# A DLRM tower on one core: the halves of the pair products moved apart, and the last turn's end in another order

## The chip, the cores and the metric

The kernel runs on one NeuronCore of a Trainium2 chip. The metric is the device time of one execution in microseconds (us). The engines are named as in the profile: PE (TensorE, the matrix products) with its weight loads PEld, DVE (VectorE), ACT (ScalarE), POOL (GpSimd, which here issues the gathers) and SP (which issues most other transfers).

## The reference

Each of 2048 rows has a dense vector and 26 vectors looked up in 26 tables, all of 128 numbers. The 351 products of every two of the 27 vectors are taken, and a perceptron of three layers follows (607 to 512 to 256 to 1):

```python
all_vecs = jnp.concatenate([dense_proj[:, None, :], sparse_embs], axis=1)   # (2048, 27, 128)
interactions = jnp.einsum('bnd,bmd->bnm', all_vecs, all_vecs)
rows, cols = np.triu_indices(27, k=1)
z = jnp.concatenate([dense_proj, interactions[:, rows, cols]], axis=1)
h = jnp.concatenate([z, r_dense_proj], axis=1)
h = jnp.maximum(h @ W_top1 + b_top1, 0.0)
h = jnp.maximum(h @ W_top2 + b_top2, 0.0)
y = h @ W_top3
```

## The kernel before

The rows are worked in eight turns (0 to 7) of two tiles of 128 rows. Every engine has an order written out by hand, and semaphores join them. PE's steps in a turn are these:

- M (`look_up`, L374 and L376): ten small tables lie on the chip, and a pair of them is looked up by products of the table with a 0/1 selection that DVE makes (L708): 32 or 40 products of 256 columns. The turns in `TURNS_WITHOUT_LAST` (0, 3, 5, 7) look up four pairs, the others five.
- T (`transpose_group`, L391): the other vectors are gathered from memory by 272 indirect transfers that POOL issues (L352), in groups of four vectors (and one of two in turns 0, 3, 5, 7); PE turns each group round and ACT copies it into `vecs` (L590). There are n groups a tile: T(0) to T(n-1) belong to the first tile of the turn, T(n) to T(2n-1) to the second. In the last turn DVE copies every other group of the second tile (L747).
- `gram` (L406): the products of the 27 vectors of a tile, in two halves of 128 short matrix instructions each (27 columns). DVE takes the result out by two transposes and a copy (`pick_products`, L759, L760, L763).
- X (`tile_pairs`, L416): three transposes bring the picked products into the layout of layer 1; ACT and DVE write them as a high and a low part (`keep_pairs`, L580, and `lower_pairs`, L715).
- Layer 1 (`layer1`) in two banks of 24 products each (6 on the dense vector, `layer1_dense`; 18 on the pairs, `layer1_pairs`), both through one PSUM bank `h1_ps`; ACT and DVE take a bank out (`relu1`, L599, and `lower_h1`, L727) before the next may start. `layer2` (24 products) and `layer3` follow; the layers of a turn run inside the next turn.

The results of M, T and X go through three PSUM banks in rotation, in the order of the list `USERS`: each waits until the user three places before has been copied out.

In turns 1 to 6 the part around the change reads, on PE:

```python
look_ups(turn)              # M, X of the turn before, T(0) to T(n-1), layer1(turn - 1, 0)
layer1(turn - 1, 1)
gram(turn, 0, 0)
transpose_group(turn, n); transpose_group(turn, n + 1)
gram(turn, 0, 1)
...                         # T(n + 2) to T(2n - 1)
look_up(turn + 1, 0)
gram(turn, 1, 0)
layer2(turn - 1)
gram(turn, 1, 1)
tile_pairs(turn, 0)
layer3(turn - 1)
```

The last turn takes its first tile's products out and through X before it turns the second tile's groups round, and it ends with `gram(7, 1, 1)`, X, `layer1_pairs(7, 0)`, `layer1(7, 1)`, `layer2(7)` and `layer3(7)`, each with its wait for ACT and DVE.

## Time and profile before

| | |
|---|---|
| median of three runs | 395.78 us (390.14 to 397.18) |
| the profiled execution, its own time | 395.07 us |
| its span, first to last instruction | 393.3 us |
| busy: PE, DVE, POOL, ACT | 86%, 66%, 67%, 29% |
| mean granted clock of TensorE | 0.965 of 2.4 GHz |

The span is what the trace shows; the execution's own time is longer by what lies around the span. Times in the rows are counted from the span's start. A granted clock of 1.00 is 2.4 GHz, 0.50 is 1.2 GHz. A wait in square brackets is the idle time of that engine just before the instruction, and behind the arrow stands what ended it; "issue" means that nothing the profile shows was waited for.

### The profile page before, as it was taken

To read this page: it belongs to the slowest core of one execution; us is meant where nothing else is said; L and a number is where in the kernel's file an instruction comes from. 1 tells how busy PE (TensorE), PEld (TensorE's weight loads), DVE (VectorE), ACT (ScalarE), POOL (GpSimd) and SP (SyncE) were. 2 spreads that over 40 slices of the span, in tenths; PEclk is the share of its full clock that TensorE was granted. 3 is DMA by queue.
4 is the path that set the end of the run, shared out by engine and by line. 5 is a ranking of instruction groups with operands and counts; after the bars stand their busy time and mean duration, and the time that the engine had idled before them with its cause. 6 is when DMAs were issued, how large, how long until landed. Compare 5 with 4: busy or idle time off the path is not lost.

```text
span 393.3 us, 13708 instructions
## 1 busy us (share of the span) xinstructions
PE 339.2 (86%) x6272; PEld 313.7 (80%) x6272; DVE 257.8 (66%) x256; ACT 112.6 (29%) x191; POOL 265.0 (67%) x280
## 2 busy tenths in 40 slices
PE   0666897799799999998999988999999989998656
PEld 0656787698789988987989987897989978987555
DVE  4798759995749934981669844982589644922320
ACT  2324263313123330342142231333132222332111
POOL 5878777777777777777777777777777777740000
PEclk9996789999999999999899999999999989999969
DMA  7999952332433343224223243324323142210000
GB/s 185 249 248 233 207 154 76 74 80 70 106 80 85 77 122 83 67 62 116 69 77 100 62 119 80 81 55 115 89 55 106 52 120 58 55 40 3 5 0 3
DMA packets 18080, 36.55 MB, mean 93 GB/s; under 512 B 5638, under 2 KB 7310, under 8 KB 18022
## 3 DMA queue, kind: packets, MB, share of 16 engines
q0 software_dynamic: 8704, 17.84, 18.4%
q1 hardware_dynamic: 9302, 17.82, 17.8%
q8 instruction: 50, 0.82, 0.9%
q14 instruction: 8, 0.07, 0.1%
q10 hardware_dynamic: 16, 0.01, 0.0%
HBM read 35.64 MB, written 0.01 MB: 91 GB/s over the span
## 4 chain that ended last, share of the span: by engine, by line
PE 74%; DVE 9%; DMA 6%; issue 5%; ACT 4%; SPq 1%; ACTq 0%; DVEq 0%
PE vec_ps L374 18%; PE vec_ps L376 16%; PE gram_ps L406 12%; PE h_ps L422 7%; PE vec_ps L391 6%; PE h_ps L423 6%; PE h_ps L424 6%; DMA table_raw<-tbl 5%; DVE select L708 4%; PE h_ps L470 2%; ACT vecs L574 1%; PE vec_ps L416 1%; ACT vecs L590 1%; DMA ids<-ids_matrix 1%; DVE gram_b L759 1%
## 5 line engine op out<-in xcount | busy, mean ns | idle before, releaser
L352 POOL DMA_INDIRECT rows<-tbl,index x272 | 264.1, 971 | 84.3 <-issue 81.1
L708 DVE TENSOR_TENSOR select<-ids,row_ps 125x1024 fp32r<-125x1024 int32 (+1 forms) x144 | 178.3, 1303 | 7.7 <-DMA ids<-ids_matrix 3.9
L374 PE MATMUL vec_ps<-select,table_hi 125*128 125x256 f32 x624 | 162.6, 299 | 21.1 <-DVE table_lo L696 13.4
L376 PE MATMUL vec_ps<-select,table_lo 125*128 125x256 f32 x624 | 158.2, 291 | 1.5 <-issue 1.5
L374 PEld LDWEIGHTS vec_ps<-select,table_hi 125*128 125x128 f32 x624 | 123.9, 199 | 26.6 <-issue 21.0
L376 PEld LDWEIGHTS vec_ps<-select,table_lo 125*128 125x128 f32 x624 | 124.8, 200 | 2.8 <-issue 2.8
L406 PE MATMUL gram_ps<-vecs 128*27 128x27 f32 x4096 | 54.0, 194 | 13.0 <-issue 8.1
L406 PEld LDWEIGHTS gram_ps<-vecs 128*27 128x27 f32 x4096 | 44.5, 105 | 23.3 <-issue 15.5
L759 DVE STREAM_TRANSPOSE gram_b<-gram_ps 128x864 f32<-128x864 f32 x16 | 17.3, 1083 | 65.2 <-PE gram_ps L406 65.2
L574 ACT COPY vecs<-vec_ps 128x512 f32<-128x512 f32 x36 | 29.2, 812 | 100.7 <-PE vec_ps L376 100.7
L590 ACT COPY vecs<-vec_ps 128x512 f32<-128x512 f32 (+1 forms) x69 | 42.6, 653 | 32.2 <-PE vec_ps L391 32.2
L391 PE MATMUL vec_ps<-ident,rows 128*128 128x128 f32 x272 | 40.6, 286 | 5.3 <-DVE pairs_lo L715 2.0
L727 DVE SCALAR_TENSOR_TENSOR h_lo<-h_ps,h_hi 128x512 fp32r<-128x512 f32 x16 | 11.1, 691 | 41.3 <-ACT h_hi L599 38.6
L391 PEld LDWEIGHTS vec_ps<-ident,rows 128*128 128x128 f32 x272 | 31.8, 145 | 7.1 <-issue 6.7
L422 PE MATMUL h_ps<-pairs_lo,w1p_hi 118*128 118x256 f32 x96 | 28.0, 292 | 1.3 <-DVE pairs_lo L715 1.3
L423 PE MATMUL h_ps<-pairs_hi,w1p_lo 118*128 118x256 f32 x96 | 27.9, 291 | 0.0
L424 PE MATMUL h_ps<-pairs_hi,w1p_hi 118*128 118x256 f32 x96 | 27.8, 290 | 0.0
L606 ACT ACTIVATE h_t<-h_ps,cols 128x256 f32<-128x256 f32 x16 | 6.7, 470 | 58.6 <-PE h_ps L424 58.6
L599 ACT ACTIVATE h_hi<-h_ps 128x512 fp32r<-128x512 f32 x16 | 9.6, 598 | 40.4 <-PE h_ps L424 40.4
L422 PEld LDWEIGHTS h_ps<-pairs_lo,w1p_hi 118*128 118x128 f32 x96 | 18.9, 197 | 1.5 <-ACT pairs_hi L580 1.5
L422 PE MATMUL h_ps<-h_lo,w_hi 128*128 128x256 f32 x64 | 18.7, 292 | 0.3 <-issue 0.2
L424 PEld LDWEIGHTS h_ps<-pairs_hi,w1p_hi 118*128 118x128 f32 x96 | 19.0, 198 | 0.0
(47 smaller groups left out, 257.1 us busy)
## 6 DMA issues: line engine op xcount, KB each, us to landing
ids<-ids_matrix SPq DMA_DIRECT2D x36, 240.0 KB
rows<-tbl,index POOLq DMA_INDIRECT x272
table_raw<-tbl SPq DMA_DIRECT2D x6, 480.0 KB
table_raw<-tbl SPq DMA_DIRECT2D x4, 600.0 KB
dense_t<-dense_by_dim SPq DMA_DIRECT2D x8, 128.0 KB
w1p<-w_pairs SPq DMA_DIRECT2D x1, 672.0 KB
ids<-ids_matrix SPq DMA_DIRECT2D x36, 10.0 KB
w2s<-w SPq DMA_DIRECT2D x1, 512.0 KB
```

The lines of the kernel that those rows point to most:

```text
L352: nc.gpsimd.indirect_dma_start(out=rows[r][:, v * D:(v + 1) * D], out_offset=None, in_=gather_tables[v][:, :], in_offset=bass.IndirectOffs ...
L374: nc.tensor.matmul(half, table_hi[m][:, c, :], chosen, start=c == 0 and i == 0, stop=False, skip_group_check=True)
L376: last = nc.tensor.matmul(half, table_lo[m][:, c, :], chosen, start=False, stop=c == STEPS[group] - 1, skip_group_check=True)
L391: last = nc.tensor.transpose(bank_of("T", turn, k)[:, i * P:(i + 1) * P], rows[r][:, v * D:(v + 1) * D], ident[:, :])
L406: last = nc.tensor.matmul(gram_ps[q * Q:q * Q + NV, j * PITCH:j * PITCH + NV], mine, mine, start=True, stop=True)
L422: nc.tensor.matmul(out, w_hi, x_lo, start=start, stop=False, skip_group_check=True)
L423: nc.tensor.matmul(out, w_lo, x_hi, start=False, stop=False, skip_group_check=True)
L424: return nc.tensor.matmul(out, w_hi, x_hi, start=False, stop=stop, skip_group_check=True)
L574: nc.scalar.copy(vecs[:, :, :, at:at + 2].rearrange("p u b m -> p (u b) m"), bank_of("M", turn, group)[:, :].rearrange("p (m b) -> p b m", ...
L590: nc.scalar.copy(vecs[:, u, :, place_of(group)], bank_of("T", turn, k)[:, 0:len(group) * P].rearrange("p (v b) -> p b v", b=P)).then_inc(k ...
L708: nc.vector.tensor_tensor(select[:, k % SELECT_RING, 0:half, :], ids[slot][:, i:i + 1, :].broadcast_to([KV, half, UB]), numbers, ALU.is_eq ...
L759: nc.vector.transpose(gram_b[:, 0:NV * PITCH], src[:, 0:NV, :])
```

## The change

In turns 1 to 6 the second bank of layer 1 (24 products) goes between the two halves of the first tile's products, with T(n) and T(n+1) ahead of the first half; X goes between `layer2` and the second half of the second tile's products. ACT's order follows. In the last turn the second tile's groups are turned round before anything is done with the first tile's products, layer 1's second bank has a PSUM bank of its own (`row_ps`, which held the numbers for the selections until the last selection was made), its dense part is done early, and 30 products whose result is not used (`keep_running`) stand around the last X. The bank order `USERS` of the last turn and the orders of ACT and DVE follow.

```diff
--- before.py
+++ after.py
@@ -167,6 +167,10 @@
 
         h1_ps = pb("h1_ps", [P, 2, UB])
         row_ps = pb("row_ps", [P, 512])
+
+        def h1_bank(turn, bank):
+            return row_ps[:, :].rearrange("p (o b) -> p o b", b=UB) if turn == TURNS - 1 and bank == 1 else h1_ps[:, :, :]
+
         h2_ps = pb("h2_ps", [P, C2, UB])
 
         index_in = sem("index_in")
@@ -224,7 +228,7 @@
             if turn < TURNS - 1:
                 USERS += [("T", turn, k) for k in range(n, 2 * n)] + [("M", turn + 1, 0), ("X", turn, 0)]
             else:
-                USERS += [("X", turn, 0)] + [("T", turn, k) for k in range(n, 2 * n)] + [("X", turn, 1)]
+                USERS += [("T", turn, k) for k in range(n, 2 * n)] + [("X", turn, 0), ("X", turn, 1)]
 
         def bank_of(kind, turn, n):
             return vec_ps[USERS.index((kind, turn, n)) % 3]
@@ -427,12 +431,14 @@
                 if bank == 0:
                     pe.wait_ge(dense_high, turn + 1)
                     pe.wait_ge(dense_low, turn + 1)
-                if turn > 0 or bank > 0:
+                if turn == TURNS - 1 and bank == 1:
+                    pe.wait_ge(selected, made_by(TURNS, 0, 0, 0))
+                elif turn > 0 or bank > 0:
                     pe.wait_ge(h1_high, turn * BANKS1 + bank)
                     pe.wait_ge(h1_low, turn * BANKS1 + bank)
                 for o in (2 * bank, 2 * bank + 1):
                     rows_o = slice(o * P, (o + 1) * P)
-                    products(h1_ps[:, o % 2, :], w1s_hi[:, rows_o], w1s_lo[:, rows_o], dense_hi[:, :], dense_lo[:, :],
+                    products(h1_bank(turn, bank)[:, o % 2, :], w1s_hi[:, rows_o], w1s_lo[:, rows_o], dense_hi[:, :], dense_lo[:, :],
                              o % 2 == 0, False)
 
             def layer1(turn, bank):
@@ -446,7 +452,7 @@
                 for o in (2 * bank, 2 * bank + 1):
                     rows_o = slice(o * P, (o + 1) * P)
                     for c in range(NC):
-                        last = products(h1_ps[:, o % 2, :], w1p_hi[:, c, rows_o], w1p_lo[:, c, rows_o],
+                        last = products(h1_bank(turn, bank)[:, o % 2, :], w1p_hi[:, c, rows_o], w1p_lo[:, c, rows_o],
                                         pairs_hi[:, c, :], pairs_lo[:, c, :], False, c == NC - 1)
                 last.then_inc(h1_made, 1)
 
@@ -463,6 +469,11 @@
                                             h1_lo[:, c, :], c == 0 and o == 0, c == C1 - 1)
                         if bank == BANKS1 - 1:
                             last.then_inc(h2_made, 1)
+
+            def keep_running(n):
+
+                for _ in range(n):
+                    nc.tensor.matmul(h2_ps[:, 0, :], w2_hi[:, 0, 0:P], h1_hi[:, 0, :], start=True, stop=True)
 
             def layer3(turn):
                 pe.wait_ge(h2_kept, (turn + 1) * C2)
@@ -508,19 +519,19 @@
                     pe.wait_ge(weights_hi, 3)
                     pe.wait_ge(weights_lo, 3)
                 look_ups(turn)
-                layer1(turn - 1, 1)
                 n = len(groups_in(turn))
-                gram(turn, 0, 0)
                 transpose_group(turn, n)
                 transpose_group(turn, n + 1)
+                gram(turn, 0, 0)
+                layer1(turn - 1, 1)
                 gram(turn, 0, 1)
                 for k in range(n + 2, 2 * n):
                     transpose_group(turn, k)
                 look_up(turn + 1, 0)
                 gram(turn, 1, 0)
                 layer2(turn - 1)
+                tile_pairs(turn, 0)
                 gram(turn, 1, 1)
-                tile_pairs(turn, 0)
                 layer3(turn - 1)
 
             turn = TURNS - 1
@@ -530,16 +541,20 @@
             gram(turn, 0, 0)
             layer2(turn - 1)
             gram(turn, 0, 1)
-            layer3(turn - 1)
-            tile_pairs(turn, 0)
             for k in range(n, 2 * n):
                 transpose_group(turn, k)
+            layer3(turn - 1)
             gram(turn, 1, 0)
             layer1_dense(turn, 0)
+            layer1_dense(turn, 1)
+            tile_pairs(turn, 0)
             gram(turn, 1, 1)
+            pe.wait_ge(y_kept, turn)
+            keep_running(20)
             tile_pairs(turn, 1)
+            keep_running(10)
             layer1_pairs(turn, 0)
-            layer1(turn, 1)
+            layer1_pairs(turn, 1)
             layer2(turn)
             layer3(turn)
 
@@ -596,7 +611,7 @@
                     act.wait_ge(h2_made, turn * C2)
                 act.wait_ge(h1_made, turn * BANKS1 + bank + 1)
                 two = slice(2 * bank, 2 * bank + 2)
-                nc.scalar.activation(h1_hi[:, two, :], h1_ps[:, :, :], ACT.Relu).then_inc(h1_high, 1)
+                nc.scalar.activation(h1_hi[:, two, :], h1_bank(turn, bank), ACT.Relu).then_inc(h1_high, 1)
 
             def relu2(turn):
                 if turn > 0:
@@ -648,14 +663,16 @@
             for turn in range(1, TURNS - 1):
                 keep_look_ups(turn)
                 n = len(groups_in(turn))
+                keep_group(turn, n)
+                keep_group(turn, n + 1)
                 relu1(turn - 1, 1)
                 raise_dense(turn)
-                for k in range(n, 2 * n):
+                for k in range(n + 2, 2 * n):
                     keep_group(turn, k)
                 relu2(turn - 1)
+                keep_pairs(turn, 0)
                 keep_dense(turn + 1)
                 keep_looked_up(turn + 1, 0)
-                keep_pairs(turn, 0)
                 give_y(turn - 1)
 
             turn = TURNS - 1
@@ -664,10 +681,10 @@
             relu1(turn - 1, 1)
             raise_dense(turn)
             relu2(turn - 1)
+            for k in range(n, 2 * n):
+                keep_group(turn, k)
             give_y(turn - 1)
             keep_pairs(turn, 0)
-            for k in range(n, 2 * n):
-                keep_group(turn, k)
             keep_pairs(turn, 1)
             relu1(turn, 0)
             relu1(turn, 1)
@@ -724,7 +741,7 @@
             def lower_h1(turn, bank):
                 two = slice(2 * bank, 2 * bank + 2)
                 dve.wait_ge(h1_high, turn * BANKS1 + bank + 1)
-                nc.vector.scalar_tensor_tensor(h1_lo[:, two, :], h1_ps[:, :, :], 0.0, h1_hi[:, two, :].bitcast(fp32),
+                nc.vector.scalar_tensor_tensor(h1_lo[:, two, :], h1_bank(turn, bank), 0.0, h1_hi[:, two, :].bitcast(fp32),
                                                ALU.max, ALU.subtract).then_inc(h1_low, 1)
 
             def sum_weights():
@@ -812,11 +829,11 @@
 
             turn = TURNS - 1
             n = len(groups_in(turn))
-            pick_products(turn, 0)
-            lower_pairs(turn, 0)
             for k in range(n, 2 * n):
                 keep_group(turn, k)
+            pick_products(turn, 0)
             pick_products(turn, 1)
+            lower_pairs(turn, 0)
             lower_pairs(turn, 1)
             lower_h1(turn, 0)
             lower_h1(turn, 1)
```

## Rows read from the trace of the kernel before

**Rows 1.** The page: engines, instruction queue, chain by engine, costliest groups.

```profile
PE 339.2 (86%) x6272; PEld 313.7 (80%) x6272; DVE 257.8 (66%) x256; ACT 112.6 (29%) x191; POOL 265.0 (67%) x280
...
q8 instruction: 50, 0.82, 0.9%
...
PE 74%; DVE 9%; DMA 6%; issue 5%; ACT 4%; SPq 1%; ACTq 0%; DVEq 0%
...
L406 PE MATMUL gram_ps<-vecs 128*27 128x27 f32 x4096 | 54.0, 194 | 13.0 <-issue 8.1
```

**Rows 2.** Timeline: start and us of gathers and of transposes that read them.

```profile
94.16 0.94 POOL L352 DMA_INDIRECT rows<-tbl,index  x1 [0.30 <-issue]
...
99.08 1.09 PE L391 MATMUL vec_ps<-ident,rows 128*128 128x128 f32 x8
...
349.13 0.94 POOL L352 DMA_INDIRECT rows<-tbl,index  x1 [0.30 <-issue]
```

**Rows 3.** Timeline of PE: what follows idle stretches ended by issue.

```profile
98.11 1.04 PE L406 MATMUL gram_ps<-vecs 128*27 128x27 f32 x94 [0.47 <-issue]
...
144.83 0.30 PE L406 MATMUL gram_ps<-vecs 128*27 128x27 f32 x13 [0.70 <-issue]
...
186.00 0.36 PE L406 MATMUL gram_ps<-vecs 128*27 128x27 f32 x21 [1.34 <-issue]
...
231.14 1.02 PE L406 MATMUL gram_ps<-vecs 128*27 128x27 f32 x70 [0.97 <-issue]
...
272.41 1.43 PE L406 MATMUL gram_ps<-vecs 128*27 128x27 f32 x79 [0.32 <-issue]
...
319.46 1.63 PE L391 MATMUL vec_ps<-ident,rows 128*128 128x128 f32 x8 [1.56 <-issue]
...
357.56 0.28 PE L422 MATMUL h_ps<-h_lo,w_hi 128*128 128x256 f32 x1 [0.18 <-issue]
...
372.03 0.70 PE L406 MATMUL gram_ps<-vecs 128*27 128x27 f32 x60 [0.99 <-issue]
```

**Rows 4.** Windows: instructions (x) on each engine between the ends of two stalls.

```profile
244.99:319.46 74.47, 70.49 (x1259) 65.16 (x1258) 53.18 (x53) 22.57 (x41) 56.19 (x61) 1.00 0.33 85
```

**Rows 5.** Timeline of PE, one half of the products of a tile.

```profile
313.27 1.83 PE L406 MATMUL gram_ps<-vecs 128*27 128x27 f32 x128
```

**Rows 6.** Windows with granted clock (PEclk): turns 3, 6 and the last.

```profile
187.93:190.20 2.27, 2.27 (x12) 2.27 (x11) 0.93 (x3) 1.00 (x2) 1.86 (x2) 0.51 0.22 58
...
320.72:323.36 2.64, 2.64 (x14) 2.64 (x13) 0.43 (x1) 0.88 (x2) 2.03 (x3) 0.52 0.27 65
...
360.60:369.40 8.80, 6.15 (x282) 4.73 (x281) 4.65 (x7) 3.01 (x6) 0.00 (x0) 1.00 0.01 2
```

**Rows 7.** Timeline of PE, turn 3 (turn 5 has the same row at 265.68).

```profile
177.13 0.36 PE L422 MATMUL h_ps<-dense_lo,w1s_hi 128*128 128x256 f32 x1 [0.91 <-DVE h_lo L727]
```

**Rows 8.** Windows, the last turn's end in six stages.

```profile
361.95:368.13 6.18, 3.55 (x24) 2.37 (x23) 4.54 (x7) 2.17 (x4) 0.00 (x0) 1.00 0.01 3
...
368.13:372.79 4.66, 3.59 (x262) 3.21 (x262) 0.01 (x1) 0.00 (x0) 0.00 (x0) 1.00 0.01 4
...
372.79:377.42 4.63, 0.99 (x3) 0.69 (x4) 2.88 (x4) 0.48 (x1) 0.00 (x0) 0.68 0.01 4
...
377.42:381.55 4.13, 4.09 (x18) 3.90 (x18) 0.00 (x0) 0.00 (x0) 0.00 (x0) 0.53 0.00 0
...
381.55:383.07 1.52, 0.00 (x0) 0.01 (x1) 0.69 (x1) 0.60 (x1) 0.00 (x0) 1.00 0.00 0
...
383.07:386.18 3.11, 3.09 (x26) 3.11 (x27) 0.00 (x0) 0.00 (x0) 0.00 (x0) 1.00 0.00 0
```

**Rows 9.** Timeline of DVE in the last turn.

```profile
365.87 0.68 DVE L747 COPY vecs<-vec_ps 128x512 f32<-128x512 f32 x1
...
372.79 1.08 DVE L759 STREAM_TRANSPOSE gram_b<-gram_ps 128x864 f32<-128x864 f32 x1 [4.74 <-PE gram_ps L406]
...
373.79 0.57 DVE L760 STREAM_TRANSPOSE gram_b<-gram_ps 128x416 f32<-128x416 f32 x1
```

## The prediction

> **What bounds the kernel now.** I read the page first: PE is busy for 86% of the span and carries 74% of the chain that ended last; POOL and DVE are busy for two thirds [rows 1]. The gathers are the first suspect for a second bound, since POOL issues one every 1.25 us without a pause. They are ahead of PE: turn 1's last gather is issued at 95.10 and its group is turned round in the second half of the eight transposes that start at 99.08; the very last is issued at 350.07, while the last turn's groups are turned round after 361.95 [rows 2, 8]. So PE's own order sets the time, and the question is where PE idles or runs slowly. The timeline of PE shows three kinds of lost time.
>
> First, stretches in which PE waits for nothing the profile names, inside or at the end of a half of the products, where no semaphore is waited for: 0.47, 0.70, 1.34, 0.97, 0.32 and 1.56 us in turns 1 to 6, each in the first tile's second half, and 0.99 in the last turn [rows 3]. The windows between two of them tell what they are. From the end of one stall (244.99) to the end of another (319.46) PE and PEld ran 2517 instructions; ten equal blocks would have 252 each [rows 4]. The page's queue for instructions moved 50 packets [rows 1], and 12544 PE instructions in 50 packets are 251 each. I read the stalls as the next block of instructions not yet there. A half of the products is 256 instructions in 1.83 us [rows 5], so a block filled with them is used up fastest. A stalled block's price is its content plus its stall. In turn 4 the stall stands 58 pairs (weight load and product) into the second half, so its block of 126 pairs held 58, the eight transposes and 60 of the first half: 118 at 0.0143 us and about 1.0 for the transposes are 2.7, with the stall 3.7 us. The same sum gives 3.2, 3.4, 4.05 and 3.0 in turns 1, 2, 3 and 5, and turn 6, whose block is the whole second half, 1.8 + 1.56 = 3.4. A block shorter than 3.0 to 4.1 us stalls for the difference.
>
> Second, the clock. It was granted at half (1.2 GHz) at the first look-up after the products in turns 3 and 6, and at layer 1 of the last turn [rows 6, 8]; before each fall PE had run only short products and transposes or idled since its last long row of 256-column products.
>
> Third, waits for ACT and DVE: 0.91 us ahead of layer 1's second bank in turns 3 and 5 [rows 7], and the stages of the last turn's end [rows 8].
>
> **The change part by part.** *Instruction blocks.* No instruction is added or removed in turns 1 to 6, so the block ends stay at the same pairs of the second half (34, 115, 107, 58, 49 and 128 pairs in [rows 3]); what changes is what lies before them. The 24 products of layer 1 at 0.12 us (26 in 3.11 [rows 8]) replace the transposes. Turn 4's block becomes 58 short pairs, 24 products, 44 short pairs: 102 x 0.0143 + 2.9 = 4.4 us, over every price found, so the 0.97 goes; likewise 0.47 and 0.32 in turns 1 and 5. Turn 2's holds only 11 of the products: 1.64 + 1.3 = 3.0 against 3.4, so 0.3 of 0.70 goes. Turn 3's holds 19: 3.85 against 4.05, so 1.14 of 1.34 goes. Turn 6's is still the whole half; its stall stays (0 gained) or goes (1.56) if its block is asked for early, while PE works off the slow products, and I take half, 0.8. Gained: 0.47 + 0.3 + 1.14 + 0.97 + 0.32 + 0.8 = 4.0. Against it, the block before has its end in layer 1 in turns 2 and 3 and holds 116 and 124 short pairs. By the price this could stall for up to 0.5 and 1.8 us; the nearest row is the last turn, where such a half behind 24 products was followed by 0.18 only, at 357.56 [rows 3]. I take 0.5 for the two together. Net 3.5, with ends at 0 (the stalls move) and at about 8.7: all 8.1 us of issue in the products [rows 1] less the last turn's 0.99 counted below, and turn 6's 1.56. X in front of the second tile's second half adds three transposes to that block; I count nothing for it (0 to 0.4), as what follows it, layer 3, waits for results long made.
>
> *Clock in turns 3 and 6.* With layer 1 between the halves, PE goes from it through one half and the transposes to the look-up, instead of two halves. 12 products took 2.27 us and would take 1.44 at 0.12; 14 took 2.64 and would take 1.68; turn 6's eight transposes took 1.63 against 1.09 in turn 1 [rows 2, 3, 6]. Together 2.3, and 0.3 for turn 3's transposes, an estimate: 2.6. Ends 0 and 2.9.
>
> *The wait of 0.91 us* in turns 3 and 5 is now covered by T(n), T(n+1) and the first half (some 2.8 us). The new neighbours wait for ACT's copies of the groups before: T(n) for one made long ago, the first half for T(n-1), up to 0.1. Gained 1.6; if that cover failed, 0. In turns 1 to 6 `relu1` of the second bank now queues on ACT behind the copies of T(n) and T(n+1), and DVE's `lower_h1` and the picking behind it; the second half (1.83 us) hides the 1.3 these take. `keep_pairs` goes ahead of `keep_dense` on ACT; its X is half a product-half earlier, so nothing waits. SP and POOL have nothing moved past them.
>
> *The last turn*, stage by stage [rows 8]. Stage 1 (6.18: first tile picked, X, groups turned round). Now the groups come first: the first of DVE's transposes 0.55, DVE's copies 0.68 + 0.68 + about 0.5 for the group of two, and then, because the next products need the first tile's taken out, its two transposes 1.08 + 0.57 [rows 9]: 4.06, with 0.1 for hops 4.15. Gained 2.0. Stage 2 (4.66: half, 6 products, half): six more products 0.72 and X about 0.41 come in; the block that stalled (0.99) now holds nine slow instructions more, 1.1 us, and I leave 0.1 of the stall: 4.9. Lost 0.2. Stage 3 (4.63: picking, X, its two parts): X at the full clock 0.45 instead of 0.99 gains 0.45, if the clock holds. The 20 unused products are 2.4 us beside DVE's 2.4 of picking, the ten 1.2 beside 1.2 of ACT and DVE: 0, or up to 0.4 lost where they run over. Moving `lower_pairs(7, 0)` behind the second picking costs 0 (X and ACT's part cover its 0.56) to 0.1. Stage 4 (18 products at half clock, 4.13): 2.16 at 0.12, gained 1.97. Stage 5 (1.52: bank 0 taken out): the second bank needs no wait, gained 1.52. Stage 6 (3.11): its 6 dense products are already done, gained 0.95. Layer 2 and what follows stay. Sum 2.0 - 0.2 + 0.45 + 1.97 + 1.52 + 0.95 = 6.7.
>
> Sum of all: 3.5 + 2.6 + 1.6 + 6.7 = 14.4. Against the profiled execution's own 395.07 (span 393.3, the rest unchanged): 380.7 us. That execution lies 0.7 under the median of the three runs, 395.78, well inside their 390.14 to 397.18.
>
> **A page against the rows.** The Trainium skill, page "Runtime: NRT & Kernel Launch", section "Instruction fetch mechanics", gives blocks of 16 KiB or 256 instructions, near the 252 of this trace, but says that fetching is hidden behind the issue of instructions. By that rule the stalls would be something else and spreading the products would gain nothing: rival B. The trace speaks against it: ten blocks fit between two stalls.
>
> **The rivals.** *B: the stalls only move*, and with them the clock falls stay. For: turns 2, 3 and 6 still have a block of nearly nothing but short pairs. Against: the 0.18 above. Then only 1.6 + 6.7 is gained: 386.8 us.
>
> *C: the clock falls before the unused products.* The last turn now goes through a half, the transposes, an idle stretch and a half before layer 1's dense part. At half clock 12 products cost 1.1 more, X 0.5, and the 20 unused ones 4.2 instead of 2.4, which holds up X by 1.8: 3.4, so 384.1. Against: the 8.8 us from 360.60 to 369.40 held just such work, and 1.00 was granted [rows 6]. The Trainium skill, page "TensorE: Matmul & The Clock Gate", section "Part 4: PE-mode transpose", says that transposes do not count as a busy engine; by that rule C is what happens. In that stretch they and the short products were all there was but for layer 3, and the clock stayed.
>
> *D: the stalls go nearly whole* (8.7 instead of 3.5): 375.5 us.
>
> *E, the slow side: the clock falls twice a turn.* Layer 1 between the halves leaves two stretches of short products and transposes a turn where there was one. If each dropped the clock, at 1.3 us a fall (2.6 for two), 12 falls would cost 15.6, while 3.5 + 1.6 + 6.7 = 11.8 is gained: 398.9. It decides from ten falls on. Against: four of the six longer stretches of before saw none.
>
> **How the numbers follow.** Forecast 0.55, B 0.20, C 0.12, D 0.10, E 0.03. About 2% is what a measurement of this kernel can tell from no change, which is 387.9 against the median. B lies so near it that I split it: faster 0.55 + 0.12 + 0.10 + 0.10 = 0.87, same 0.10, slower 0.03. The range goes from D, with its bound, to B, with a microsecond of the runs' spread: 375 to 388.
>
> **What would show it.** In turns 1, 4 and 5 no idle stretch by issue in the first tile's second half; turn 6's stall at 0 to 1.6. A granted clock of 1.00 from the start-up to the end. No wait ahead of layer 1's second bank in turns 3 and 5. At the end: the second tile's first half some 4.2 us after the first tile's second half ended, layer 1's 36 pair products in one row of some 4.3 us. A granted clock of 0.50 within the last 30 us, or stalls by issue of 5 us or more in turns 1 to 6, would prove a step wrong.

## The result, and the profile after

The changed kernel takes 381.25 us (median of ten runs, 379.75 to 385.69) where the kernel before took 394.53 beside it (ten runs, 390.14 to 397.37): the ratio is 0.9715, with a 95% interval of 0.9662 to 0.9767. The ratios, here and in the table, leave out the slow runs, those more than 1.5% above the fastest of their kernel, while the medians are of all runs; by the ratio the gain is some 11.2 us. The forecast was 380.7 with a range of 375 to 388. The execution that was profiled took 384.29 us, with a span of 382.5, so the two profiled executions differ by 10.8 us and the medians by 13.3. The section on the reasons comes back to that.

The page after, with the lines that answer to [rows 1]:

```profile
PE 336.6 (88%) x6302; PEld 310.9 (81%) x6302; DVE 257.4 (67%) x256; ACT 112.2 (29%) x191; POOL 265.7 (69%) x280
...
q8 instruction: 50, 0.82, 0.9%
...
PE 74%; POOL 10%; issue 6%; DVE 4%; ACT 3%; DMA 2%; ACTq 0%; DVEq 0%
...
L410 PE MATMUL gram_ps<-vecs 128*27 128x27 f32 x4096 | 54.3, 193 | 10.4 <-issue 4.5
```

PE has 30 instructions more (the unused products) and is busy 2.6 us less, since it ran at the full clock for longer. Idle time by issue in the pair products fell from 8.1 to 4.5 us. DVE's share of the chain fell from 9% to 4% and POOL's rose to 10%; most of this is the start-up, where the chain now runs through the gathers up to 57 us instead of a table's transfer and DVE's selections, and behind it no gather stands in the chain. In the last turn PE's waits for DVE fell from 8.2 to 2.1 us.

The timeline of PE after, at the idle stretches by issue behind the start-up (the answer to [rows 3]):

```profile
108.28 0.26 PE L410 MATMUL gram_ps<-vecs 128*27 128x27 f32 x9 [0.37 <-issue]
...
113.77 0.48 PE L410 MATMUL gram_ps<-vecs 128*27 128x27 f32 x36 [0.40 <-issue]
...
142.62 0.28 PE L428 MATMUL h_ps<-pairs_hi,w1p_hi 118*128 118x256 f32 x1 [0.33 <-issue]
...
146.62 0.30 PE L410 MATMUL gram_ps<-vecs 128*27 128x27 f32 x13 [0.68 <-issue]
...
153.11 0.36 PE L410 MATMUL gram_ps<-vecs 128*27 128x27 f32 x24 [0.42 <-issue]
...
179.15 0.41 PE L395 MATMUL vec_ps<-ident,rows 128*128 128x128 f32 x2 [0.30 <-ACT vecs L605]
...
183.03 0.39 PE L426 MATMUL h_ps<-dense_lo,w1s_hi 128*128 128x256 f32 x1 [0.97 <-issue]
...
244.48 0.28 PE L410 MATMUL gram_ps<-vecs 128*27 128x27 f32 x11 [1.03 <-issue]
...
283.72 0.37 PE L410 MATMUL gram_ps<-vecs 128*27 128x27 f32 x24 [0.16 <-issue]
...
316.38 1.09 PE L395 MATMUL vec_ps<-ident,rows 128*128 128x128 f32 x8 [0.78 <-issue]
...
353.22 0.28 PE L426 MATMUL h_ps<-h_lo,w_hi 128*128 128x256 f32 x1 [0.73 <-issue]
...
361.85 1.26 PE L410 MATMUL gram_ps<-vecs 128*27 128x27 f32 x128 [1.15 <-DVE gram_b L777]
```

The stalls in the first tile's second half are gone in turns 1, 3, 4 and 5. Turn 2 has 0.68 where it had 0.70, turn 6 has 0.78 where it had 1.56, and turn 3 has a new one of 0.97 inside layer 1. The wait of 0.91 ahead of layer 1 [rows 7] became 0.30 ahead of a transpose (179.15; the same at 264.62). The second tile of turn 4 still stalls, for 1.03. Idle time by issue in turns 1 to 6 adds up to 5.1 us, just over the 5 us that the forecast had named as a sign of a wrong step.

Windows (length, then busy time of PE, PEld, DVE, ACT and POOL, granted clock, DMA share, GB/s) over turns 2 to 6 and the last turn, each from its first look-up product on. Before:

```profile
114.16:333.87 219.71, 208.13 (x3940) 193.53 (x3939) 150.30 (x149) 62.07 (x114) 166.35 (x176) 0.98 0.33 84
333.87:393.27 59.40, 46.30 (x814) 42.27 (x813) 22.75 (x28) 13.21 (x27) 12.27 (x13) 0.94 0.07 18
```

After; the last five rows are the end, split so as to answer to [rows 8] (groups turned round; last tile's products; picking and X; layer 1; what follows):

```profile
115.01:328.98 213.97, 205.55 (x3939) 190.45 (x3939) 149.93 (x148) 61.30 (x114) 161.86 (x172) 1.00 0.33 85
328.98:382.05 53.07, 47.52 (x844) 43.92 (x843) 23.33 (x29) 13.45 (x27) 16.45 (x18) 1.00 0.10 25
...
357.37:361.85 4.48, 3.33 (x30) 2.21 (x24) 3.42 (x6) 1.68 (x3) 0.00 (x0) 1.00 0.01 4
361.85:366.43 4.58, 4.56 (x271) 4.22 (x271) 0.69 (x1) 0.48 (x1) 0.00 (x0) 1.00 0.01 4
366.43:370.86 4.43, 4.36 (x41) 4.05 (x34) 3.40 (x5) 0.48 (x1) 0.00 (x0) 1.00 0.02 4
370.86:375.23 4.37, 4.37 (x37) 4.37 (x37) 0.69 (x1) 0.60 (x1) 0.00 (x0) 1.00 0.01 4
375.23:382.48 7.25, 4.27 (x30) 3.12 (x28) 0.69 (x1) 1.80 (x4) 0.00 (x0) 0.97 0.01 1
```

The clock was at 1.00 from turn 2 to the end of PE's work (it fell at 382.05, behind PE's last product). The span splits into the time up to turn 2's first product (114.16 before, 115.01 after), turns 2 to 6 (219.7 and 214.0) and the last turn (59.4 and 53.5). Nothing was gained ahead of turn 2, 5.7 us in turns 2 to 6 and 5.9 in the last turn.

### The profile page after: what moved, and what is told of

Read it like the earlier page. It is cut to its first block, busy times and chain, and to the rows that moved or that the text cites. A ratio compares the mean times of both kernels' runs of the same rounds, so it can differ in the third digit from the quotient of the medians.

```text
span 382.5 us, 13767 instructions
## 1 busy us (share of the span) xinstructions
PE 336.6 (88%) x6302; PEld 310.9 (81%) x6302; DVE 257.4 (67%) x256; ACT 112.2 (29%) x191; POOL 265.7 (69%) x280
## 4 chain that ended last, share of the span: by engine, by line
PE 74%; POOL 10%; issue 6%; DVE 4%; ACT 3%; DMA 2%; ACTq 0%; DVEq 0%
PE vec_ps L378 18%; PE vec_ps L380 16%; PE gram_ps L410 12%; POOL rows L356 10%; PE h_ps L426 7%; PE h_ps L428 6%; PE h_ps L427 6%; PE vec_ps L395 6%; PE h_ps L481 2%; ACT vecs L589 1%; DVE select L725 1%; DMA rows<-tbl,index 1%; PE h_ps L476 1%; DVE table_lo L713 1%; PE vec_ps L420 1%
## 5 line engine op out<-in xcount | busy, mean ns | idle before, releaser
L378 PE MATMUL vec_ps<-select,table_hi 125*128 125x256 f32 x624 | 160.8, 297 | 20.4 <-DVE table_lo L713 12.9
L378 PEld LDWEIGHTS vec_ps<-select,table_hi 125*128 125x128 f32 x624 | 122.0, 195 | 26.7 <-issue 21.0
L380 PEld LDWEIGHTS vec_ps<-select,table_lo 125*128 125x128 f32 x624 | 123.1, 197 | 0.6 <-issue 0.6
L395 PE MATMUL vec_ps<-ident,rows 128*128 128x128 f32 x272 | 39.0, 276 | 8.7 <-DMA rows<-tbl,index 3.5
L395 PEld LDWEIGHTS vec_ps<-ident,rows 128*128 128x128 f32 x272 | 30.2, 140 | 12.2 <-issue 7.6
L428 PE MATMUL h_ps<-pairs_hi,w1p_hi 118*128 118x256 f32 x90 | 25.4, 282 | 0.3 <-issue 0.3
L426 PE MATMUL h_ps<-pairs_lo,w1p_hi 118*128 118x256 f32 x90 | 25.5, 283 | 0.1
L427 PE MATMUL h_ps<-pairs_hi,w1p_lo 118*128 118x256 f32 x90 | 25.4, 282 | 0.0
L428 PE MATMUL h_ps<-h_hi,w_hi 128*128 128x256 f32 x64 | 18.0, 282 | 0.0
L427 PE MATMUL h_ps<-h_hi,w_lo 128*128 128x256 f32 x64 | 18.0, 282 | 0.0
```

Source lines behind the costliest of these rows:

```text
L378: nc.tensor.matmul(half, table_hi[m][:, c, :], chosen, start=c == 0 and i == 0, stop=False, skip_group_check=True)
L380: last = nc.tensor.matmul(half, table_lo[m][:, c, :], chosen, start=False, stop=c == STEPS[group] - 1, skip_group_check=True)
L395: last = nc.tensor.transpose(bank_of("T", turn, k)[:, i * P:(i + 1) * P], rows[r][:, v * D:(v + 1) * D], ident[:, :])
L426: nc.tensor.matmul(out, w_hi, x_lo, start=start, stop=False, skip_group_check=True)
L427: nc.tensor.matmul(out, w_lo, x_hi, start=False, stop=False, skip_group_check=True)
L428: return nc.tensor.matmul(out, w_hi, x_hi, start=False, stop=stop, skip_group_check=True)
```

## The experiments

Theory: the change gains by three separate things, layer 1 between the halves (stalls, clock and one wait in turns 1 to 6), the clock held by the unused products, and the last turn's order with its second bank. Rivals: the stalls only move; the clock stays up without the unused products; X's new place or the second bank does nothing. The table has all runs. Its last three columns split the span of the profiled execution as above. In the expectations "end" is the last turn from its first product on, called there the start of its second half or of its second look-up, and "middle" is what lies before it, from the start named there.

| run | median us (runs) | ratio to before, 95% | to turn 2 | turns 2 to 6 | last turn |
|---|---|---|---|---|---|
| before | 394.53 (10) | | 114.2 | 219.7 | 59.4 |
| after | 381.25 (10) | 0.9715 [0.9662, 0.9767] | 115.0 | 214.0 | 53.5 |
| e1_turns | 391.9 (4) | too few runs | 114.3 | 212.5 | 62.3 |
| e2_end | 385.69 (4) | 0.9798 [0.9722, 0.9873] | 113.4 | 216.1 | 53.6 |
| e3_no_dummies | 383.83 (4) | 0.9751 [0.9676, 0.9826] | 113.4 | 212.2 | 55.4 |
| e4_shift_before | 393.77 (10) | 1.0013 [0.9963, 1.0063] | 115.4 | 213.8 | 61.9 |
| e5_dummies_only | 390.6 (5) | 0.9898 [0.977, 1.0025] | 115.8 | 219.0 | 58.1 |
| e6_turns_dummies | 385.1 (4) | 0.9819 [0.9727, 0.9911] | 112.3 | 212.5 | 58.2 |
| e7_after_shift | 382.45 (4) | 0.9749 [0.9658, 0.984] | 114.1 | 212.8 | 54.0 |
| e8_one_bank | 384.65 (4) | 0.9797 [0.9699, 0.9895] | 114.1 | 212.9 | 56.2 |
| e9_quarters | 383.12 (4) | 0.9684 [0.9614, 0.9753] | 112.0 | 215.2 | 53.6 |
| e10_x_only | 392.98 (10) | 0.9954 [0.9909, 0.9998] | 113.4 | 217.7 | 62.2 |
| e11_layer1_only | 390.94 (10) | 0.9925 [0.9888, 0.9961] | 112.9 | 212.6 | 60.3 |
| e12_x_back | 383.76 (6) | 0.9737 [0.9687, 0.9787] | 113.2 | 213.7 | 54.1 |

Before, measured again beside each group of variants, had a median of 393.73 for e1 to e4, 395.11 for e5 to e8, 394.18 for e9 to e11 and 394.66 for e12. The intervals of most variants overlap with that of after, so what a variant says of one part of the change rests mainly on the stages of its profile, one execution each.

**e1_turns: only the orders of turns 1 to 6.** To the kernel before, this alone (ACT's `keep_group` and `keep_pairs` follow as in the change):

```diff
-                layer1(turn - 1, 1)
                 n = len(groups_in(turn))
-                gram(turn, 0, 0)
                 transpose_group(turn, n)
                 transpose_group(turn, n + 1)
+                gram(turn, 0, 0)
+                layer1(turn - 1, 1)
...
-                gram(turn, 1, 1)
                 tile_pairs(turn, 0)
+                gram(turn, 1, 1)
```

> Only the orders of turns 1 to 6 are changed (layer 1 between the halves, X ahead of the last half, ACT's order); the last turn is that of before. My theory (instruction blocks that come late, plus the clock and the wait of 0.91 us): the stretch from turn 1's first long look-up to the last turn's is shorter by 8.3 us, as it is between the traces of before and after (270.5 to 262.2), so about 386 us; the idle stretches by issue stand at the same pairs as in the trace of after. Rival 1, only the clock and the wait count: 2.6 + 1.6 = 4.2 us, 390. Rival 2, the turns are hidden behind the gathers and all came from the last turn: 394.5.

Measured: 391.9 (386.97 to 394.1), by the median a miss by 6; one of the four runs came within 1 us of the expectation. Turns 2 to 6 took 212.5, as short as was hoped, but the last turn, whose code is before's, took 62.3 instead of 59.4. The windows of this run tell why:

```profile
114.28:326.80 212.52, 205.08 (x3939) 190.40 (x3938) 149.88 (x148) 61.12 (x113) 160.71 (x171) 1.00 0.33 85
326.80:389.08 62.28, 48.91 (x814) 44.87 (x813) 23.57 (x29) 13.74 (x27) 15.92 (x17) 0.89 0.08 21
368.79:382.44 13.65, 10.83 (x49) 10.28 (x50) 1.25 (x2) 1.49 (x3) 0.00 (x0) 0.50 0.00 0
```

From the last X on PE ran at half clock for 13.65 us, through layer 1 and into layer 2; in the profile of before the clock was down in X and the first bank of layer 1 only [rows 8]. What the middle gained the end partly gave back.

**e2_end: only the last turn changed**, turns 1 to 6 as before.

> Only the last turn is changed (groups first, second bank, unused products); turns 1 to 6 are those of before. My theory: the end is shorter by the 5.9 us that the two traces show from the last turn's second look-up on (59.4 to 53.5), against 6.7 forecast: about 388.5 us. Rival: the two parts are not independent, the clock falls in turn 6 as before and carries into the end: less than 4 us, 391 or more.

Measured: 385.69 (384.95 to 386.07), 2.8 better than expected. The last turn takes 53.6, that of the whole change, at a granted clock of 1.00; so the end doesn't need the new turns. The middle took 216.1 in this run although its order is before's: the clock fell nowhere in turns 2 to 6, and the stalls stood at before's places (turn 3's behind 107 pairs, for 1.02).

**e3_no_dummies: the change without the 30 unused products.**

```diff
-            pe.wait_ge(y_kept, turn)
-            keep_running(20)
             tile_pairs(turn, 1)
-            keep_running(10)
```

> The changed kernel without its 30 unused products. My theory: PE then runs only three transposes between the last half and layer 1's pair products, the granted clock falls to 0.5 there as it did before the change, and some 20 to 30 products run at 0.21 us instead of 0.12: 2 to 3 us more, less 0.3 for the overrun of the unused ones: about 383.5 us. Rival: the denser order alone holds the clock, the unused products only cost their overrun: about 381.0.

Measured: 383.83 (382.84 to 384.26), as expected. The last turn takes 55.4 instead of 53.5. Windows of its end, and its waits in the timeline:

```profile
362.00:368.00 6.00, 2.11 (x133) 1.72 (x133) 3.34 (x5) 0.96 (x2) 0.00 (x0) 1.00 0.01 3
368.00:371.60 3.60, 3.60 (x18) 3.60 (x19) 0.00 (x0) 0.00 (x0) 0.00 (x0) 0.53 0.00 0
371.60:380.00 8.40, 6.45 (x48) 5.30 (x46) 1.38 (x2) 2.40 (x5) 0.00 (x0) 1.00 0.00 1
...
366.07 0.59 PE L420 MATMUL vec_ps<-ident,pairs_b 128*117 128x128 f32 x3 [2.46 <-DVE pairs_b L777]
367.91 0.38 PE L426 MATMUL h_ps<-pairs_lo,w1p_hi 118*128 118x256 f32 x1 [1.25 <-DVE pairs_lo L729]
```

PE idled for 2.46 and 1.25 us around X, and layer 1 then began at half clock: 18 products in 3.6 us. From the start of X to layer 1 this run took 367.91 - 366.07 = 1.84 us, and after, with ten products between, 370.86 - 369.02 = 1.84 as well: these ten lie wholly in waits that are there anyway. The twenty ahead of X took 2.59 us (366.43 to 369.02), where this run waited 2.46, so they held X up by about 0.13.

**e4_shift_before: before, with ten tiny products (40 instructions) at the start.**

```diff
+            for _ in range(10):
+                nc.tensor.matmul(h2_ps[0:NV, 0, 0:NV], ident[:, 0:NV], ident[:, 0:NV], start=True, stop=True)
             look_up(0, 0)
```

> The kernel before with ten tiny matrix products (40 instructions, 27 columns, result not used) in PE's order at the very start, where PE idles for 10 us. If the stalls are late blocks of instructions, every block ends 40 instructions, 20 pairs, earlier: the stalls in the first tile's second half move from pairs 34, 115, 107, 58, 49 and 128 to 14, 95, 87, 38, 29 and 108, and the last turn's from 68 to 48. Their sum changes by what the shifted blocks hold, here 1 to 3 us less, about 392.5 us. Rival: the stalls belong to the place in the work (a transfer, a port): they stay at the same pairs and the time stays at 394.5.

Measured: 393.77 (391.88 to 398.89), no change. The timeline of PE in turn 3 and in the last turn:

```profile
184.08 1.15 PE L406 MATMUL gram_ps<-vecs 128*27 128x27 f32 x87
185.99 0.54 PE L406 MATMUL gram_ps<-vecs 128*27 128x27 f32 x41 [0.76 <-issue]
...
365.99 0.60 PE L406 MATMUL gram_ps<-vecs 128*27 128x27 f32 x48
367.81 0.87 PE L406 MATMUL gram_ps<-vecs 128*27 128x27 f32 x80 [1.22 <-issue]
```

Before, these stalls came behind 128 - 21 = 107 and 128 - 60 = 68 pairs [rows 3]; now behind 87 and 48. Forty instructions, twenty pairs of weight load and product, moved each by twenty pairs, hundreds of microseconds later. The places are fixed by the count of PE's instructions. Windows from the span's start into turn 2's stall, of before, of after and of this run, say the same: each holds 1983 of PE's products.

```profile
0.00:144.80 144.80, 114.40 (x1983) 106.33 (x1984) 109.04 (x104) 46.55 (x69) 109.70 (x116) 0.95 0.55 135
...
0.00:146.60 146.60, 113.73 (x1983) 105.34 (x1984) 108.89 (x104) 46.65 (x69) 111.38 (x117) 0.97 0.54 132
...
0.00:146.00 146.00, 116.30 (x1983) 108.28 (x1984) 108.78 (x104) 46.61 (x69) 110.55 (x117) 0.94 0.54 134
```

What a stall waits for stands in the trace's records of the packets on queue q8, which the page only counts (50 of 16384 bytes). In before, one ran from 142.04 to 143.44, and turn 2's stall ended at 144.83; one from 183.08 to 184.65, and turn 3's ended at 186.00. Behind 96 us the 14 profiles have 143 stalls by issue of more than 0.15 us, and 140 of them ended 1.20 to 1.65 us after such a packet had come in, though packets start at least 3.2 us apart. So PE waited there for its next block of instructions.

Turn 6's stall of 1.56 is gone, and turns 2 to 6 take 213.8, but the last turn lost its clock for 13.65 us (369.27 to 382.92, granted 0.50) and took 61.9.

**e5_dummies_only: before with the unused products alone** (e3's lines added to the kernel before).

> The kernel before with one part of the change alone: the 20 and the 10 unused products around the last turn's second X. Two runs of the study (turns only, shifted start) ended in 61.9 to 62.3 us after the start of the last turn's second half, with the clock at half for 13.65 us from X on, where the profiled run of before took 59.4 with 6.83 us at half. Theory (the clock is a term of the end of its own, held by the unused products whatever the order): no fall between the last half and the end; the end takes 57 to 58 us, with the unused products themselves costing up to 2 us; 391.5 us, 2 below before's 393.7. Rival (the clock falls anyway or the unused products cost what they give): 393.7.

Measured: 390.6 (387.52 to 394.67); the interval of the ratio reaches over 1. The clock was at 1.00 through the last turn's work, which took 58.1, 1.3 less than in before's profile and 4 less than in e1 and e4. The profiled run was long by its turns 2 to 6 (219.0), where the clock fell once.

**e6_turns_dummies: e1 with the unused products.**

> The orders of turns 1 to 6 (first experiment) and the 30 unused products, with the last turn's old order. Theory: the first experiment's middle was 10 us shorter, and most of it was given back because the clock fell for 13.65 us in the end; with the clock held the end goes from 62.3 to 57 or 58 us and the time to 387. Rival: the first experiment's shortfall lies elsewhere (its start, its stalls), and it stays at 390 to 392.

Measured: 385.1 (384.4 to 386.07), where e1 had 391.9. The windows, to be read against e1's:

```profile
112.27:324.76 212.49, 205.49 (x3940) 190.63 (x3939) 149.55 (x148) 60.98 (x114) 160.70 (x171) 1.00 0.33 85
324.76:382.90 58.14, 48.44 (x844) 44.19 (x843) 23.61 (x29) 13.68 (x27) 18.77 (x20) 0.99 0.10 26
```

The same middle, and a last turn of 58.2 instead of 62.3. The two profiled executions differ by 6.1 us: 4.1 are the last turn, where the clock now held, and 2.0 the start (112.3 and 114.3), which varies from run to run. So the clock in the end is most of e1's shortfall, not all of it.

**e7_after_shift: after with e4's 40 instructions at the start.**

> The changed kernel with ten tiny products (40 PE instructions, under 1 us of work) ahead of everything, so that every later instruction block ends 20 pairs earlier. Theory (a stall is a block that is used up faster than the next one comes): the stalls of after move by 20 pairs, to the 70th pair of M(1,1)'s first half, the 95th of M(2,0)'s second, the 53rd of M(2,1)'s, the 94th of M(4,1)'s, the 41st of M(7,1)'s, and by the content of the blocks (3.0 to 4.1 us each wanted) their sum in turns 1 to 6 goes from 5.1 to about 3 us: 379 us, faster than after. Rival (stalls belong to places of the program, not to counts): the stalls stay where they are and the time is 382.

Measured: 382.45 (382.07 to 383.49), no faster than after. In turn 4:

```profile
240.20 1.25 PE L410 MATMUL gram_ps<-vecs 128*27 128x27 f32 x95
242.43 0.43 PE L410 MATMUL gram_ps<-vecs 128*27 128x27 f32 x33 [0.98 <-issue]
```

The place moved by twenty pairs once more (after: 128 - 13 = 115, the last 13 in rows of 11 and 2). The sizes did not follow: 1.11, 1.64, 0.48, 0.98 and 0.67 make 4.9 us, where after has 5.1. So the block theory holds for the places, and the price of 3.0 to 4.1 us a block didn't foretell the sum.

**e8_one_bank: after without the second bank for layer 1.**

```diff
-            return row_ps[:, :].rearrange("p (o b) -> p o b", b=UB) if turn == TURNS - 1 and bank == 1 else h1_ps[:, :, :]
+            return h1_ps[:, :, :]
...
             layer1_dense(turn, 0)
-            layer1_dense(turn, 1)
...
-            layer1_pairs(turn, 1)
+            layer1(turn, 1)
```

> The changed kernel without the second bank for layer 1 in the last turn: layer 1's second bank goes back to the first's memory, and all of it runs behind the pairs of the first. Theory (forecast's stages): the 12 dense products no longer fill the wait for the last tile's squares (1.15 us left of it in after, so up to 1.5 more), and PE waits again for DVE's lower half of the first bank (0.9 us) in the middle of layer 1, some 2.3 us more in all: 383.5. Rival (the wait for squares and for the bank are covered by the unused products' surplus of 1 to 2 us): 381.5.

Measured: 384.65 (383.14 to 385.87); the last turn takes 56.2, 2.7 more than after. The wait is back in the timeline of PE, and layer 1 takes 6.87 us instead of 4.37:

```profile
373.01 0.36 PE L426 MATMUL h_ps<-dense_lo,w1s_hi 128*128 128x256 f32 x1 [1.56 <-DVE h_lo L741]
...
369.08:375.95 6.87, 5.31 (x42) 5.13 (x43) 0.69 (x1) 0.60 (x1) 0.00 (x0) 1.00 0.01 2
```

The wait for the first tile's products, which I had expected to grow by 1.5, stayed at 1.16: the dense products come behind it, not in it. What came back is the wait for the bank and the six products behind it.

**e9_quarters: the idea carried further.** The products of turns 1 to 6 in quarters, with the layers between:

```diff
-                gram(turn, 0, 0)
-                layer1(turn - 1, 1)
-                gram(turn, 0, 1)
+                quarter(turn, 0, 0)
+                layer1_dense(turn - 1, 1)
+                quarter(turn, 0, 1)
+                layer1_pairs(turn - 1, 1, 0)
+                quarter(turn, 0, 2)
+                layer1_pairs(turn - 1, 1, 1)
+                quarter(turn, 0, 3)
...
-                gram(turn, 1, 0)
-                layer2(turn - 1)
+                quarter(turn, 1, 0)
+                layer2(turn - 1, (0,))
+                quarter(turn, 1, 1)
                 tile_pairs(turn, 0)
-                gram(turn, 1, 1)
+                quarter(turn, 1, 2)
+                layer2(turn - 1, (1,))
+                quarter(turn, 1, 3)
```

> The changed kernel with the idea carried further: in turns 1 to 6 the products of a tile come in quarters of 64 pairs, with layer 1's dense products, the two halves of its pairs' products, and the two halves of layer 2 between them. Theory (a stall is a run of blocks that is used up faster than blocks come): after's stalls of 5.1 us in turns 1 to 6 are in blocks that are nearly all products of pairs; with layers spread over them about half goes, 2 to 3 us: 378 to 379 us. Rival (blocks come at a steady price over a whole turn's dense stretch, so what counts is the content of the stretch, not its order within): the stalls move and keep their sum, 381 to 382 us, as the shifted version of after already hinted.

Measured: 383.12 (380.33 to 383.76). The stalls of turns 1 to 6 are seven, 5.3 us in all; the largest:

```profile
180.28 0.24 PE L414 MATMUL gram_ps<-vecs 128*27 128x27 f32 x3 [1.04 <-issue]
...
241.48 0.28 PE L414 MATMUL gram_ps<-vecs 128*27 128x27 f32 x11 [1.39 <-issue]
```

The time is above both ranges and nearer the rival's, and the stalls kept their sum as the rival had it: a finer mix inside a turn showed no gain over the coarse one.

**e10_x_only and e11_layer1_only: e1's two moves one by one** (each half of e1's diff alone, with ACT's order).

> The kernel before with one of the two moves in turns 1 to 6 alone: X ahead of the second tile's second half, and ACT keeping the pairs earlier; layer 1 stays where it was. Theory: the stall at the end of turn 6's second half becomes shorter by X's 0.5 us (1.1 to 1.6 us before), the stalls in the first tile's second half and the two waits of 0.91 stay: a gain of at most 1 us, 393 us. Rival (X behind the last half holds ACT's later copies and so the next look-ups' banks): 391 or less.

> The other move alone: layer 1's second bank between the halves of the first tile, with two transposes ahead of the first half; X stays behind the second tile's second half. Theory: the stalls in the first tile's second half of turns 3, 4 and 5 go (1.3, 0.5 to 1.0, 0.3 to 0.6), the waits of 0.91 become 0.3, and from the first look-up behind the second tile's start to the last turn (the part of the run behind the varying start) it takes 212 to 214 us where old orders took 214 to 220; with the end as before, about 390 us. Rival (X makes the difference): 394.

Measured: 392.98 (390.3 to 395.65) for X, 390.94 (387.64 to 396.15) for layer 1. Windows over turns 2 to 6 and the last turn, first of X alone:

```profile
113.42:331.14 217.72, 206.21 (x3939) 192.27 (x3938) 150.26 (x148) 61.96 (x114) 164.68 (x175) 0.99 0.33 84
331.14:393.30 62.16, 47.88 (x814) 43.66 (x813) 23.37 (x29) 13.48 (x27) 13.83 (x15) 0.92 0.07 19
```

and of layer 1 alone:

```profile
112.94:325.57 212.63, 206.03 (x3940) 191.03 (x3939) 149.64 (x148) 60.76 (x113) 160.81 (x171) 1.00 0.34 85
325.57:385.80 60.23, 46.78 (x814) 42.36 (x813) 23.30 (x29) 13.80 (x27) 18.92 (x20) 0.94 0.10 25
```

Layer 1's place alone brings turns 2 to 6 to e1's length. X alone leaves turn 6's stall (1.64 at 318.67 in its timeline, where 0.5 less than before's was expected) and both waits of 0.91. Layer 1's move takes the transposes T(n) and T(n+1) along, ahead of the first half; which of the two takes the stalls away no run separates.

**e12_x_back: after with X of turns 1 to 6 put back** behind the second half, with ACT's copies.

> The changed kernel with X of turns 1 to 6, and ACT's copies of the pairs, put back behind the second tile's second half; layer 1 between the halves and the last turn's end stay as changed. Theory (layer 1's place gives all of the middle's gain, X's move none): the stall of about 1 us near the end of turn 4's second tile goes, the one at the end of turn 6's second half stays under 0.8, the middle from turn 2's first look-up behind X to the last turn's second half takes 212 to 214 us as with X moved, and the time is after's own, 380 to 382 us; any gain is under 1 us. Rival (X's move is worth its 0.5 us in each of six turns): 383.5 to 384.5.

Measured: 383.76 (381.71 to 384.98), by its median in the rival's range, while its turns 2 to 6 take 213.7, as the theory had it (after: 214.0), and turn 4's stall didn't go (1.43 where after has 1.03). Whether X's move is worth up to 2 us or nothing stays open: the interval of this ratio and that of after overlap for the most part.

No variant is clearly faster than after, whose own runs reach from 379.75 to 385.69: e9's ratio is a little lower (0.9684), well inside the interval of after's, and its median higher.

## Why the prediction was right, and where it wasn't

The time was right by 0.6 us, the mechanism in its main points, and the split of the sum was off. In the profiled pair the forecast's 7.7 us for turns 1 to 6 stand against 5.74 - 0.85 = 4.9, and its 6.7 for the last turn against 5.9. But the pair isn't typical. The five profiles with layer 1 in its old place (before, e2, e4, e5, e10) have 213.8 to 219.7 in turns 2 to 6, median 217.7; the nine with it moved 212.2 to 215.2, median 212.8: 4.9 gained. The five with before's last turn (before, e1, e4, e10, e11) have 59.4 to 62.3, median 61.9; the five with all of the new one (after, e2, e7, e9, e12) 53.5 to 54.1, median 53.6: 8.3 gained. Together 13.2, and the medians of the times differ by 13.3. So the middle was priced too high and the end too low, by some 2.8 and 1.6 us, since before's profiled execution happened to have two clock falls in turns 2 to 6, where the other four of its order have one or none, and the shortest last turn of the five. That the time came within 0.6 us is in part luck: these two errors pull against each other, and the forecast's gain of 14.4 is above what was measured in any way (10.8 in the profiled pair, 11.2 by the ratio, 13.3 by the medians).

*Instruction blocks* (3.5, ends 0 and 8.7). That the stalls belong to blocks of a fixed count is shown by e4 and e7, and that a late block is what they wait for by the packets named under e4. That layer 1 between the halves takes them away where they were was right in turns 1, 3, 4 and 5, right for turn 6 (0.8 was taken, 0.78 measured), and wrong for turn 2, which kept 0.68 of 0.70 instead of 0.4; in the other profiles with layer 1 moved it had from under 0.15 to 0.98. The block that ends in layer 1 stalled for 0.33 and 0.97 in turns 2 and 3, where 0.5 was allowed for the two. The forecast's counts there don't fit each other: 11 and 19 products in the later block leave 13 and 5 for the one before, and with 116 and 124 short pairs that makes 129 and not 126; the trace has 11 and 3 of layer 1's products ahead of these stalls. Of the second tiles' stalls in before (1.07 at 107.71 in turn 1, 1.52 at 244.99 in turn 4) the sum took nothing, and gave no reason; 1.03 stayed in turn 4, and turn 1 had two of 0.37 and 0.40.

From turn 2 on stalls by issue fell from 6.8 to 4.4 us in the profiled pair. Over all profiles the same sum is 5.0 to 7.4 with layer 1 in its old place (five, median 6.8) and 2.5 to 5.0 with it moved (nine, median 3.2): 3.6 went, so the forecast's 3.5 was near for the whole, though not place by place.

The price by content failed as a rule for the size: at one place, the end of turn 6's first tile, runs with this order (after, e1, e3, e6 and e8) had from under 0.15 to 0.78, and in e7 and e9 the sum over turns 1 to 6 stayed at 5 us whatever the mix. That is the step which the sign of 5 us points at. A steady rate at which blocks come over a whole dense stretch would do that, and packets that start at least 3.2 us apart fit it; it is argued, not shown, all the more as runs with after's order of turns 1 to 6 (e1, e3, e6, e8) have 3.9 to 4.4 us where after has 5.1, so that one profile can't tell 1 us of gain from none. Rival B, that stalls only move, may be right between e7, e9 and after, and is wrong between before and after.

The page of the Trainium skill named in the forecast ("Runtime: NRT & Kernel Launch", section "Instruction fetch mechanics") is borne out in the size of a block and not in its word that fetching is mostly hidden: here 0.2 to 2.0 us showed at single block ends.

*Clock in turns 3 and 6* (2.6). Right in the direction: with layer 1 moved, the granted clock over turns 2 to 6 was 1.00 in the nine profiles. Its size was that of one execution: e2 and e4, with the old order, had 1.00 too, and e5 and e10 one fall each. The mechanism is open: each of these four falls (186.73 and 319.85 in before, 245.59 in e5, 146.08 in e10) began within 0.8 us of the end of a stall by issue of 1.34 to 2.05 us, so what held the clock may have been shorter stalls and not the place of the long products; stalls of up to 1.65 us also passed without a fall, and no run separates the two. The end of the bound, 0, was as near as the value taken.

*The wait of 0.91* (1.6). 0.3 remains in each of turns 3 and 5, ahead of T(n+1) (179.15), for ACT's copy of the group that used its bank three places before: 1.2. The forecast looked at T(n) and at the first half, and not at T(n+1).

*The last turn* (6.7). Stage 1 gained 6.18 - 4.48 = 1.7 instead of 2.0, stage 2 0.1 where 0.2 was to be lost (the stall of 0.99 went whole here; in e2, e7, e9 and e12, with the same end, 0.4 to 0.6 of it stood), stage 3 0.2 instead of 0.45, and stages 4 to 6, layer 1, took 4.37 instead of 8.6 (377.42 to layer 2's start at 386.02): 4.2 against 4.44. Against it, layer 2 of turn 6 stalled for 0.73 instead of 0.18 [rows 3]. By experiments the 8.3 of the medians split into 3.8 for the clock (61.9 to e5's and e6's 58.1), 1.9 for the order (to e8's 56.2) and 2.6 for the second bank (to 53.6). In the new order the clock is worth less: without the unused products e3 took 55.4, 1.8 more than 53.6, with the clock at half for some 3.4 us. The mis-sized term is the clock: the sum counted what [rows 8] showed, some 2.4 us in stages 3 and 4, and in three of the five profiles with before's end the last turn was some 2.7 us longer than there (e1, e4, e10).

*Rivals C and E* didn't come: the clock was at 1.00 from turn 2 on in all profiles of the changed order that have the unused products. The Trainium skill ("TensorE: Matmul & The Clock Gate", section "Part 4: PE-mode transpose") says that transposes do not count as PE-busy in the same way. From that the forecast let C follow. It didn't come: the windows from 357.37 to 366.43 hold short products beside the transposes, and an idle microsecond, at 1.00. No run here has a long stretch of transposes alone, so the sentence itself isn't tested. Without the unused products the clock fell behind X (e3), after waits of 2.46 and 1.25 us.

## What to carry to other kernels

Price a change against the spread of several executions, not against one: here the profiled one had its clock falls in other places than most. An order that shortens the body can lose its gain in the tail when PE idles there, so try it together with something that keeps PE at work in waits that are there anyway; e1 and e6 differ by nothing else, and the last turn by 4.1 us. Stalls at instruction blocks move with every instruction added ahead of them, so a stall that "went" has to be looked for behind its old place, and a finer mix of long and short instructions showed no gain here over the first one.

## What was not expected of the hardware

The same end, with the same instructions, was at half clock for 6.83 us in two executions (before, e11), 10.24 in another (e10) and 13.65 in two more (e1, e4), though nothing ahead of it in that turn differed but a few stalls. The start varied as well: turn 2 began between 112.0 and 115.8 us, without any relation to the edits. And forty instructions at the start, under 1 us of work, moved stalls 360 us later by exactly twenty pairs, without any change of the time.
